# A recommendation tower on one core: a new order in the tail, layer 2's bias on VectorE, fewer rests, GpSimd in the last moves

**Profile.** The page is one execution under the profiler, slowest core; times in us unless marked ns, Lnnn a source line. Parts: engine busy times, 40 slices in busy tenths (PEclk is TensorE's granted clock), DMA queues, the critical chain, the costliest instruction groups (busy, mean ns, idle before and its releaser), DMA issues.

```text
span 137.4 us, 2414 instructions
## 1 busy us (share of the span) xinstructions
PE 110.0 (80%) x948; PEld 88.1 (64%) x948; DVE 75.4 (55%) x125; ACT 70.9 (52%) x138; POOL 68.3 (50%) x84
## 2 busy tenths in 40 slices
PE   5999999999999999843253311279999999989992
PEld 4786786767777788632121111069996998978980
DVE  2699999999999996100100000037983595126511
ACT  4599999999999998100110000036581373123520
POOL 3788878887878878877778778400000000000000
PEclk9999999999999999997555555557999999999999
DMA  3898583676967896211211112100000000000000
GB/s 94 316 320 278 190 245 103 248 250 169 239 229 259 208 380 250 62 44 51 57 38 57 50 45 55 41 7 0 5 0 0 5 5 0 0 0 5 0 0 1
DMA packets 6282, 14.78 MB, mean 108 GB/s; under 512 B 1840, under 2 KB 1973, under 8 KB 6272
## 3 DMA queue, kind: packets, MB, share of 16 engines
q1 hardware_dynamic: 4330, 10.68, 23.9%
q0 software_dynamic: 1920, 3.94, 9.7%
q10 hardware_dynamic: 22, 0.02, 0.1%
HBM read 14.64 MB, written 0.00 MB: 107 GB/s over the span
## 4 chain that ended last, share of the span: by engine, by line
PE 79%; issue 17%; DVE 2%; ACT 0%; POOL 0%; POOLq 0%; DVEq 0%
PE bank L669 31%; PE gram L694 18%; PE bank L720 8%; PE bank L735 6%; PE gram L652 4%; PE bank L709 3%; PE bank L679 3%; PE gram L679 2%; PE bank L730 2%; PE bank L657 2%; PE bank L639 1%; DVE xT L613 1%; DVE h1T L594 0%; DVE h2w L603 0%; PE bank L740 0%
## 5 line engine op out<-in xcount | busy, mean ns | idle before, releaser
L380 POOL DMA_INDIRECT gath<-in_tbl,idx x45 | 48.0, 1066 | 14.4 <-issue 12.0
L669 PE MATMUL bank<-onehot,parts 128*128 128x512 f32 x176 | 44.0, 403 | 0.0
L694 PE MATMUL gram<-xT 128*64 128x54 f32 x512 | 24.5, 241 | 22.0 <-issue 21.5
L558 DVE TENSOR_TENSOR onehot<-gram,row 128x1536 fp32r<-128x1536 f32 x22 | 37.7, 1749 | 1.6 <-PE gram L652 1.6
L669 PEld LDWEIGHTS bank<-onehot,parts 128*128 128x128 f32 x176 | 32.9, 192 | 7.6 <-issue 1.0
L694 PEld LDWEIGHTS gram<-xT 128*64 128x64 f32 x512 | 20.8, 154 | 25.9 <-issue 25.1
L571 DVE COPY_PREDICATED stage<-overlaid,gram 128x192 f32<-128x192 int32 x16 | 5.9, 371 | 38.5 <-ACT stage L493 38.4
L493 ACT COPY stage<-gram 128x192 f32<-128x192 f32 x16 | 4.9, 320 | 39.8 <-remote 29.9
L380 POOL DMA_INDIRECT table<-in_tbl,idx x15 | 14.2, 945 | 4.4 <-issue 4.4
L483 ACT ACTIVATE onehot<-distance 128x512 fp32r<-128x512 f32 x22 | 13.9, 632 | 0.7
L550 DVE TENSOR_TENSOR parts<-table,parts 128x1024 fp32r<-128x1024 f32 (+1 forms) x12 | 13.5, 1125 | 0.0
(11 more groups left out here) (45 smaller groups left out, 74.9 us busy)
## 6 DMA issues: line engine op xcount, KB each, us to landing
table<-in_tbl SPq DMA_DIRECT2D x11, 512.0 KB, 3.7
ids_bc<-in_ids_rows SPq DMA_DIRECT2D x9, 256.0 KB
wp<-in_w_pairs SPq DMA_DIRECT2D x1, 768.0 KB
gath<-in_tbl,idx POOLq DMA_INDIRECT x45
w_sb<-in_w SPq DMA_DIRECT2D x1, 512.0 KB
dense_qj<-in_dense_qj SPq DMA_DIRECT2D x1, 256.0 KB
denseT<-in_dense_t SPq DMA_DIRECT2D x1, 256.0 KB
wd<-in_w_dense_a SPq DMA_DIRECT2D x1, 256.0 KB
```

The lines of the kernel that those rows point to most:

```text
L380: nc.gpsimd.indirect_dma_start(gathered(t, s), None, tables[GATHERED[s]], bass.IndirectOffsetOnAxis(idx[:, t * TABLES + GATHERED[s]:t * TA ...
L558: nc.vector.tensor_tensor(onehot[:, i % 2, c, :], bcast_bank(i, "vector").unsqueeze(1).broadcast_to([P, len(chunks), BATCH]), row[:, c].un ...
L669: last = nc.tensor.matmul(dst, parts[:, i % 2, part, c * DIM:(c + 1) * DIM], onehot[:, i % 2, c, :], start=(c == 0 and part == 0), stop=(c ...
L694: last = nc.tensor.matmul(gram[u // 2][64 * half:64 * half + 64, u % 2, q * 2 * FEATURES:(q + 1) * 2 * FEATURES], items, items[:, :, 0:FEA ...
```

**Timings so far.**

| what | value |
|---|---|
| median of 3 executions | 139.73 us (139.68 to 139.97) |
| the profiled execution | 139.18 us |
| its span, first to last instruction | 137.4 us |
| mean granted TensorE clock | 0.888 |
| TensorE busy | 110.0 us (80% of the span) |
| VectorE, ScalarE, GpSimd busy | 75.4, 70.9, 68.3 us |
| last gather ended | 87.5 us |
| last one-hot product ended | 56.6 us |

**Task.**

```python
e = stack([tbl_0[ids[:, 0]], ..., tbl_25[ids[:, 25]]], axis=1)        # 512 x 26 x 128
combined = concatenate([dense[:, None, :], e], axis=1)                # 512 x 27 x 128
inter = einsum('bfd,bgd->bfg', combined, combined)                    # Gram matrix per sample
z = concatenate([dense, inter[:, iu, ju]], axis=1)                    # pairs above the diagonal
h = maximum(concatenate([z, dense], axis=1) @ W_top1 + b_top1, 0)     # 607 -> 512
h = maximum(h @ W_top2 + b_top2, 0)                                   # 512 -> 256
y = h @ W_top3                                                        # 256 -> 1
```

**Patch.** Six things are done. GpSimd rests only in tiles 0 and 1. Layer 2's bias is added by VectorE for tiles 0 to 2, from a bias that is loaded to all partitions (`b2_bc`); for tile 3 it stays a product, placed between tile 3's last two groups. Tile 1's last two groups go ahead of the first Gram unit, and the steps of the later tiles are put in another order. Tile 3's last two groups and its layer 1 use Gram banks. Of tile 3's sixteen moves VectorE makes six, ScalarE five and GpSimd five, and layer 1 of tile 3 waits for all three. The broadcast of the indices at the start signals VectorE and ScalarE apart.

```diff
--- before.py
+++ after.py
-SCALAR_MOVES = (2, 3)
+MOVERS = {"vector": (0, 1), "scalar": (2, 3)}
+LATE_MOVERS = {"vector": {(k, j) for k in (0,) for j in range(4)} | {(1, 0), (1, 1)},
+               "scalar": {(k, j) for k in (2,) for j in range(4)} | {(1, 2)},
+               "gpsimd": {(k, j) for k in (3,) for j in range(4)} | {(1, 3)}}
...
-GROUP_BEHIND = {1: 1, 3: 1, 5: 1, 7: 1, 8: 1, 9: 1}
+GROUP_BEHIND = {1: 1, 3: 1, 5: 1, 7: 1, 8: 1, 9: 1, NOH - 1: 2}
...
+RESTING_TILES = 2
 LATE_TILE = TILES - 1
+BIAS_BY_TENSOR = (LATE_TILE,)
...
-    steps += gram(0, 0) + take(1) + gram(0, 1) + take(1) + gram(0, 2) + gram(0, 3) + [("sum",)]
-    steps += moves(0) + grams(1)
-    steps += moves(1) + layer1(0) + take(4) + [("layer2", 0)] + grams(2)
-    steps += take(2) + moves(2) + layer1(1) + take(1) + [("layer2", 1)] + layer1(2) + take(1)
-    steps += [("group_rest", *steps[-1][1:])] + grams(3) + moves(3)
-    return steps + [("layer2", 2)] + last_layer1(3) + [("layer2", 3), ("turn",)]
...
+    steps += grams(0) + [("sum",)] + moves(0) + grams(1) + take(2) + layer1(0) + take(2) + moves(1)
+    steps += [("layer2", 0)] + grams(2) + moves(2) + layer1(1) + take(1) + [("layer2", 1)] + take(1) + layer1(2)
+    steps += take(1) + [("bias", 3)] + take(1)
+    steps += [("group_rest", *steps[-1][1:])] + grams(3) + moves(3) + [("layer2", 2)] + heads(3)
+    return steps + products(3) + [("layer2", 3), ("turn",)]
...
+    for s in first_touches():
+        if early_group(s) or late_group(s):
+            bank_of[s] = ("unit", 2 * EARLY_REGION + (s[1] * len(GROUPS) + s[2]) % 2)
+        elif late_layer1(s):
+            bank_of[s] = ("unit", s[2])
...
-            sp.dma_start(b2_row[:], b2).then_inc(b2_loaded, 16)
+            sp.dma_start(b2_bc[:], b2.broadcast_to([P, H2])).then_inc(b2_loaded, 16)
...
-                    nc.gpsimd.memset(rest[:], 0.0).then_inc(rested, 1)
-                    pool.wait_ge(rested, len(GROUPS) * t + g + 1)
+                    if t < RESTING_TILES:
+                        nc.gpsimd.memset(rest[:], 0.0).then_inc(rested, 1)
+                        pool.wait_ge(rested, len(GROUPS) * t + g + 1)
+
+            pool.wait_ge(bank_full, USE[("layer1", LATE_TILE - 2, 1)] + 1)
+            pool.wait_ge(staged, len(UNITS) * TILES)
+            for j in range(4):
+                for dst, src in moves(("moves", LATE_TILE, j), "gpsimd"):
+                    last = nc.gpsimd.tensor_copy(dst, src)
+            last.then_inc(late_moved, 1)
...
-                    nc.vector.scalar_tensor_tensor(out=h2w[:], in0=bank_at(s)[:, 0:H2], scalar=0.0, in1=w3_bc[:],
+                    before_relu = bank_at(s)[:, 0:H2]
+                    if t not in BIAS_BY_TENSOR:
+                        if t == 0:
+                            dve.wait_ge(b2_loaded, 16)
+                        before_relu = h2[:]
+                        nc.vector.tensor_tensor(h2[:], bank_at(s)[:, 0:H2], b2_bc[:], ALU.add).then_inc(biased, 1)
+                        dve.wait_ge(biased, t + 1)
+                    nc.vector.scalar_tensor_tensor(out=h2w[:], in0=before_relu, scalar=0.0, in1=w3_bc[:],
...
-                    last.then_inc(bcast_full, 1)
+                        nc.tensor.matmul(bcast_bank(i, engine), pick[:, i:i + 1].broadcast_to([NOH, P]),
+                                         ids_r[:], start=True, stop=True).then_inc(bcast_full[engine], 1)
...
+                    if late_group(s):
+
+                        pe.wait_ge(staged, len(UNITS) * t)
...
+                elif s[0] == "bias":
+                    pe.wait_ge(b2_loaded, 16)
+                    pe.wait_ge(ones_ready, 1)
...
+                    nc.tensor.matmul(bank_at(("layer2", s[1]))[:, 0:H2], ones[:], b2_bc[0:1, :], start=True, stop=False)
...
+                    if t == LATE_TILE:
+
+                        pe.wait_ge(staged, len(UNITS) * t + part + 1)
...
+                    if t == LATE_TILE:
+                        pe.wait_ge(late_moved, 1)
...
-                    nc.tensor.matmul(dst[:, 0:H2], ones[:], b2_row[:], start=True, stop=False)
...
-                                                    start=False, stop=(c == H1 // P - 1))
+                                                    start=(c == 0 and t not in BIAS_BY_TENSOR),
+                                                    stop=(c == H1 // P - 1))
```

More of the change, by code:

```diff
@@ L196, in early_group, with late_group, late_layer1, first_touches @@
     return s[0] == "group" and s[1] * len(GROUPS) + s[2] < EARLY_GROUPS
+def late_group(s):
+    return s[0] == "group" and s[1] == LATE_TILE and s[2] >= len(GROUPS) - 2
+def late_layer1(s):
+    return s[0] == "layer1" and s[1] == LATE_TILE
+def first_touches():
+    touched = [("layer1" if s[0] == "head" else "layer2", *s[1:]) if s[0] in ("head", "bias") else s for s in STEPS]
+    return list(dict.fromkeys(s for s in touched if s in USE))
 def plan_banks():
     bank_of, ring = {}, 0
-    for s in USES:
-        if early_group(s):
-            bank_of[s] = ("early", (s[1] * len(GROUPS) + s[2]) % 2)
+    for s in first_touches():
[3 more added lines that the diff above has]
+            bank_of[s] = ("unit", s[2])
         else:
@@ L320, in bank_at, with moves @@
                 return bank[n // 2][:, n % 2, :]
-            return gram[EARLY_REGION][:, n, :]
+            return gram[n // 2][:, n % 2, :]
+        def moves(s, engine):
+            _, t, j = s
+            for k in range(CLASSES):
+                if (k, j) not in LATE_MOVERS[engine] if t == LATE_TILE else k not in MOVERS[engine]:
+                    continue
+                yield (pairs[32 * k:32 * k + 32, t % 2, :, QUADS * j:QUADS * j + QUADS],
+                       stage[32 * j:32 * j + 32, t % 2, j % 2, BLOCKS * k:BLOCKS * k + BLOCKS, :])
         @block.sync
@@ L500, in _ @@
                         act.wait_ge(staged, len(UNITS) * (t + 1))
-                    for dst, src in moves(s, SCALAR_MOVES):
+                    for dst, src in moves(s, "scalar"):
                         last = nc.scalar.copy(dst, src)
@@ L582, in _ @@
                         dve.wait_ge(staged, len(UNITS) * (t + 1))
-                    for dst, src in moves(s, [k for k in range(CLASSES) if k not in SCALAR_MOVES]):
+                    for dst, src in moves(s, "vector"):
                         last = nc.vector.tensor_copy(dst, src)
@@ L704, in _ @@
                     dst = bank_at(("layer1", t, part))
-                    for engine in evicted_by(FREED_WITH[("layer1", t, part)]):
-                        wait_evicted(engine, FREED_WITH[("layer1", t, part)])
+                    if t == LATE_TILE:
+                        pe.wait_ge(staged, len(UNITS) * t + part + 1)
+                    else:
+                        for engine in evicted_by(FREED_WITH[("layer1", t, part)]):
+                            wait_evicted(engine, FREED_WITH[("layer1", t, part)])
                     for n, c in enumerate(PARTS_OF_H1[t][part]):
```

39 lines of the change are left out of this document (18 added, 21 removed).

**Predicted.** Bounds: a slow TensorE stretch tied to GpSimd's gathers, then TensorE's own work from 90.58 us. Gains of 2.2 + 1.9 + 0.3 = 4.4 us take the profiled 139.18 to 134.8, plus 0.55: 135.4 us, range 134.0 to 138.0.

**Outcome.** The kernel now needs 1.7% less time.

The changed kernel takes 137.39 us (median of 10 runs) where the kernel before takes 139.51 on the same chip (10 runs): a ratio of 0.983, with an interval from 0.980 to 0.987. It is faster by some 2.3 us. The forecast was 4.3 us. Its profiled execution takes 138.08 us, with a span of 136.26 (137.37 before).

What follows compares the result with a forecast made beforehand.

Steps and rivals of the forecast that it cites:

- The tie of the slow stretch to the gathers: TensorE's slow stretch before 90.6 us ends a fixed lag behind GpSimd's last gather; dropping rests gains 2.2 us.
- The rival that the rests let TensorE through: Back-to-back gathers stop TensorE, moving 43 Gram passes and 16 one-hot products behind the stretch: 141.3 us, chance 0.10.
- The rival that the stretch is not tied: TensorE's slow stretch ends at 90.6 us whatever the gathers do, so dropping rests brings nothing: 137.6 us, chance 0.15.
- The bias products: In layer 2, three products of 0.62 us leave TensorE's chain while VectorE's adds stay hidden: 1.9 us gained.
- The wait ahead of layer 2 of tile 0: TensorE transposes two groups instead of four there and no longer needs a bank VectorE's eviction frees: 0.3 us gained.
- The seven transposes: Those of tile 1's last groups go into 0.68 us of TensorE idle before 57.27 us: gain taken as 0.
- From restart to end: From the start of TensorE's unbroken Gram run to the span's end: 44.6 us expected, against 46.8 before.
- Tile 3's moves: GpSimd's five, 0.25 us each after a 0.24 us wait, end at 128.1 us, hidden before layer 1 by 0.3 us.
- take turns: GpSimd's and VectorE's moves in tile 3 exclude each other, starting layer 1 1.2 us late: 136.6 us, chance 0.14.

Runs made afterwards that it cites:

- the variant with the bias products: The changed kernel with layer 2's bias as a TensorE product in all four tiles and no add on VectorE: ratio 0.995 to the kernel before.
- two movers: The changed kernel with tile 3's sixteen moves on VectorE and ScalarE alone, eight each, none on GpSimd: ratio 0.986 to the kernel before.
- the last run: The changed kernel with TensorE held after 12 Gram passes until tile 3's rows have landed, and no GpSimd rests in any tile: 135.66 us, ratio 0.978.

**Why the prediction was half right.**

**The tie of the slow stretch to the gathers: the step that failed.** "TensorE resumes at 88.4 instead of 90.6: 2.2 us gained" took the lag of 2.8 us behind the last rest for a constant. The last gather came 2.2 us earlier, as worked out (85.28). But the lag, 3.1 us behind the gather before, is 4.8 and 5.0 in two profiles of the changed kernel, 4.8 in the kernel before without the late rests, 2.9 with fewer gathers, and 1.7 where TensorE was held. And in this pair of profiles 32 passes fewer came through ahead of the run. They lengthen it by 1.87 us, together with the clock: before, the half level lasts from 90.6 to 94.5; after, the granted clock is 0.50 up to 96 us, some 6 us after the restart, as this table by stretch of after shows:

```profile
90.00:95.00 5.00, 4.95 (x93) 4.96 (x94) 2.00 (x7) 1.28 (x4) 0.00 (x0) 0.50 0.02 5
95.00:96.00 1.00, 1.00 (x24) 1.00 (x24) 0.96 (x4) 0.58 (x3) 0.00 (x0) 0.50 0.00 0
96.00:97.00 1.00, 1.00 (x39) 1.00 (x36) 0.95 (x5) 0.96 (x4) 0.00 (x0) 0.97 0.00 0
```

At the full pace (the last 97 of the 171 passes in the 3.1 us from 94.5 to 97.58) 32 passes are 1.0 us; the rest, some 0.8, is the later rise. This last part is not shown to belong to the change: the clock was back at 1.00 some 4.7 us after the restart in the second profile of the changed kernel, and 3.9 us after it in the variant with the bias products. In the two profiles 0.5 us of earlier start less 1.87 is a loss of 1.3 us in place of the forecast 2.2 gained. The number of passes varies from execution to execution: the two variants that touch the tail alone (bias products, two movers) had 76 and 72 ahead of the run, with lags of 4.5 and 4.4 us. The runs put the term between nothing (rests back in the changed kernel) and a loss of 1.0 us (rests out of the kernel before).

**The rival that the rests let TensorE through** came nearest to what was seen, but with a price three times too high (6.0 us against 1.87) and a condition that wasn't needed: 32 passes were displaced, not 43 and a one-hot table, and the one-hot products were hardly touched (their end is at 57.33, and at 56.06 in the variant with the bias products, against 56.59 before). The rival that the stretch is not tied gave 137.6, the nearest number (137.4), for a wrong reason: with eleven gathers less the run began 15.9 us earlier. That the measured time lies inside the stated range is owed to this rival's 137.6, by which the range was drawn, and so to luck: without the 2.2 us of the rests the sum gives nearly what was measured.

**The bias products:** 1.9 us forecast, 1.90 measured. Three adds of 0.424 us (0.45 taken) stayed hidden. **The wait ahead of layer 2 of tile 0:** 0.26 us, gone. The seven transposes stand directly behind the one-hot products (57.17), and no cost of them shows: in the second profile the first Gram pass starts 0.70 us after those products end (58.20 against 57.50), before the change 0.68. The other 0.3 us of the 2.45 are several pieces near 0.1: layer 2's eight products take 1.99 us in all four tiles before, and 1.89 in tiles 0 and 3 after. **From restart to end** 44.6 us were forecast and 46.2 measured: the run is 1.87 us longer, and what follows it is 0.25 shorter than the sum had it.

**Tile 3's moves:** 0.25 us each taken, 0.263 measured; the wait ahead of them was 0.15 us (126.94 to 127.09), not 0.24. GpSimd and VectorE did not take turns: six VectorE copies took 1.52 us, 0.253 each, as before the change. The cover is smaller than the 0.3 us forecast, 0.15 us (128.57 against 128.72). The Trainium skill's "GPSIMD Engine Reference", section "Key points", has GpSimd contend with VectorE's instructions in a two-port mode or with two inputs in SBUF; these copies have one input, and VectorE's were not lengthened here. Whether GpSimd's were is not shown, as no run has them alone.

**What stays open.** The runs show that the hold-up ends with the gathers, that it lasts 3.1 us longer behind them when Gram passes are issued beside them, that 12 and 32 passes go through unharmed, and that reports can come late. The number of passes alone does not set it: in the kernel without rests it was there by the last one-hot products, ahead of any Gram pass, and in the last run, the same program up to there, the copy came on time (56.32, right behind the products). The runs do not show through what the gathers and TensorE's reports meet, whether the profiler's recording, on in every execution, has a part in it, nor what sets the number that goes through at once (30 and 31 in the changed kernel, 40 and 38 in its two tail variants, 38 with fewer gathers, 42 in two bursts before); later holds were not tried.

**A better version** than both is the changed kernel with TensorE held after 12 or 32 Gram passes: 0.975 of the time before, 3.4 us, against 2.3 us for the change alone.

**What to carry to other kernels.**

A stretch in which an engine idles on "issue" has a cause that the profile doesn't name, and a lag read once is no constant: before a term of the sum rests on it, work out what happens if the lag grows. Work pushed beside a hold-up may be worth nothing: here stopping TensorE for 29 us cost no time, and stopping it before the pile-up began gained 1 us. Three products taken out of an engine's unbroken chain, by contrast, were worth their length to within 0.05 us.

**What the runs showed that was not expected.**

The report that TensorE's products were done, seen by the copy that waits for it, came 33.3 us after their end in the kernel without rests, 1.7 and 0.03 us in two profiles of the changed kernel, and 0.04 before. The clock's return to the upper level came 3.9 us after the restart of the run before, and 6.0 and 4.7 us after it in two profiles of the changed kernel, with the same passes without a break. GpSimd made five small copies in 1.48 us beside VectorE's six in 1.52, so for work of this size it was as good a mover as the others.
